# Moving the first head's maximum row, the last chunk's key parts and the last bias in a fused FFN, attention, FFN kernel

## What was changed

Four things move; no operation is added or left out.

- GpSimd: the split of the first head's maxima (`max_parts(0, 0)`) comes between the sum (`qk_sum`) and the rest (`qk_rest`) of the last chunk's k, and no longer waits for the last values (`v_ready`).
- TensorE: the first head's transpose is made ahead of half 4 instead of half 7 of the second head's maximum scores.
- ScalarE: `mrow_copy(0, 0)` comes ahead of the middle part of the last chunk's k; SyncE: `load_mrow(0, 0)` comes ahead of the six stores of the last chunk's k parts.
- VectorE: `add_bias` of the last chunk comes behind the maxima of all 64 heads instead of ahead of those of the second.

```diff
+FIRST_MT_AT = 4
...
-            store_parts(NCH // CPB - 1, 1)
+            store_parts(NCH // CPB - 1, 1, only=(0,))
             load_mrow(0, 0)
+            store_parts(NCH // CPB - 1, 1, only=(1,))
...
+            def qk_sum(c, w):
+                z = 2 * c + w
+                pool.wait_ge(rot_ready, z + 1)
+
+                at_least(pool, mid_ready, z - 1)
+                nc.gpsimd.tensor_tensor(qf[:, w, :], rot[:, w, 0, :], rot[:, w, 1, :], ALU.add).then_inc(rot_sum, 1)
+
+            def qk_rest(c, w):
+                z = 2 * c + w
+                pool.wait_ge(rot_sum, z + 1)
+                pool.wait_ge(hi_ready, z + 1)
+                nc.gpsimd.tensor_tensor(rest[:, w, :], qf[:, w, :], parts[:, w, 0, :], ALU.subtract).then_inc(rest_ready, 1)
+
+            def qk_lo(c, w):
+                z = 2 * c + w
+                pool.wait_ge(rest_ready, z + 1)
+                pool.wait_ge(mid_ready, z + 1)
+                nc.gpsimd.tensor_tensor(parts[:, w, 2, :], rest[:, w, :], parts[:, w, 1, :], ALU.subtract).then_inc(lo_ready, 1)
...
+            pool.wait_ge(stacks_ready, 1)
+            last_chunk = NCH - 1
+            qk_sum(last_chunk, 0)
+            qk_rest(last_chunk, 0)
+            qk_lo(last_chunk, 0)
+            qk_sum(last_chunk, 1)
+            max_parts(0, 0)
+            qk_rest(last_chunk, 1)
+            qk_lo(last_chunk, 1)
             pool.wait_ge(v_ready, NCH)
-            pool.wait_ge(stacks_ready, 1)
...
-            for w in range(2):
-                hi_part(NCH - 1, w)
-                mid_part(NCH - 1, w)
+            hi_part(NCH - 1, 0)
+            mid_part(NCH - 1, 0)
+            hi_part(NCH - 1, 1)
...
             mrow_copy(0, 0)
+            mid_part(NCH - 1, 1)
...
             for i in range(HALVES):
-                if i == MT_AT:
+                if i == FIRST_MT_AT:
                     max_transpose(0, 0, first=True)
                 max_scores(0, 1, i)
...
             keep_values(last_chunk, B - 1, 1)
-            add_bias(last_chunk)
-            dve.wait_ge(bias_added, NCH)
...
                 if u == 1:
                     invert_denominator(0)
 
+            add_bias(last_chunk)
+            dve.wait_ge(bias_added, NCH)
             norm_attention(0, 0)
```

More of the change, by code:

```diff
@@ L326, in _, with store_parts @@
                 sp.dma_start(where, weight).then_inc(w_loaded, 16)
-            def store_parts(r, u):
+            def store_parts(r, u, only=(0, 1)):
                 for w, stack, which in ((0, q_stack, Q_PARTS), (1, k_stack, K_PARTS)):
+                    if w not in only:
+                        continue
                     sp.wait_ge(lo_ready, 4 * r + 2 * u + w + 1)
@@ L472, in _, with split @@
             pool.wait_ge(stacks_ready, 1)
-            def split(r, u):
-                for w in range(2):
[L477 to L489, removed]
+            def qk_sum(c, w):
[13 more added lines that the diff above has]
+                nc.gpsimd.tensor_tensor(parts[:, w, 2, :], rest[:, w, :], parts[:, w, 1, :], ALU.subtract).then_inc(lo_ready, 1)
+            def split(c):
+                for w in range(2):
+                    qk_sum(c, w)
+                    qk_rest(c, w)
+                    qk_lo(c, w)
+            for u in range(CPB):
+                split(u)
+            with pool.Fori(1, NCH // CPB - 1) as r:
+                for u in range(CPB):
+                    split(CPB * r + u)
+            split(NCH - 2)
             PER = 4
@@ L517, in v_head @@
                                       .rearrange("p n k d -> p (n k) d")).then_inc(vh_ready, 1)
+            pool.wait_ge(stacks_ready, 1)
[7 more added lines that the diff above has]
+            qk_lo(last_chunk, 1)
             pool.wait_ge(v_ready, NCH)
-            pool.wait_ge(stacks_ready, 1)
             def head(r, u):
-                max_parts(r, u)
+                if not (isinstance(r, int) and r == 0 and u == 0):
+                    max_parts(r, u)
                 v_head(r, u)
```

## The computation

```python
x = x + 0.5 * ffn(layernorm(x))     # router: top 2 of 8 experts; each: (val * silu(gate)) @ W2
x = x + attention(layernorm(x))     # 16 heads of 8, rotary on q and k, softmax over 1024 keys
x = x + 0.5 * ffn(layernorm(x))     # the same ffn again

# attention, for each of 4 * 16 = 64 (batch, head) pairs
q, k, v = split((x @ qkv_w + qkv_b), 3)
q, k = rotary(q), rotary(k)
attn = softmax(q @ k.T * 8 ** -0.5) @ v
out = attn @ out_w + out_b
```

## The kernel as it stood

| what | value |
|---|---|
| time, median of 3 | 1324.37 us |
| time of the profiled execution | 1324.05 us |
| its span | 1322.1 us |
| granted TensorE clock, mean | 0.984 |
| TensorE matmuls busy | 1269.0 us (96%) |
| VectorE busy | 1112.9 us (84%) |
| ScalarE busy | 809.9 us (61%) |
| GpSimd busy | 143.4 us (11%) |

### One profiled run, no edit

How to read it: one execution, slowest core, us unless ns; L and a number is a source line. 1 busy time by engine, 2 the same in 40 slices (tenths; PEclk the granted TensorE clock), 3 DMA queues, 4 the chain that set the end, 5 groups by cost and what they waited for, 6 DMA issues and landing times.

```text
span 1322.1 us, 32042 instructions
## 1 busy us (share of the span) xinstructions
PE 1269.0 (96%) x10240; PEld 616.0 (47%) x10240; DVE 1112.9 (84%) x2306; ACT 809.9 (61%) x1540; POOL 143.4 (11%) x450
## 2 busy tenths in 40 slices
PE   6999999999889999999999999999999999999998
PEld 3666666667522222222222222222223776767776
DVE  7888867887789999999999999999994787777775
ACT  4433333333239999999999999999997333333332
POOL 1020122111221111111111111111110000000000
PEclk9999999999969999999999999999998999999999
DMA  7010111011211100101101011010010100000000
GB/s 207 1 30 19 49 49 48 12 37 49 67 54 32 42 31 31 40 30 39 32 30 40 31 31 40 30 40 31 31 54 14 35 27 27 27 27 21 13 9 9
DMA packets 52265, 48.49 MB, mean 37 GB/s; under 512 B 10080, under 2 KB 44768, under 8 KB 52192
## 3 DMA queue, kind: packets, MB, share of 16 engines
q1 hardware_dynamic: 52192, 47.61, 12.4%
HBM read 23.86 MB, written 23.33 MB: 36 GB/s over the span
## 4 chain that ended last, share of the span: by engine, by line
PE 89%; DVE 5%; issue 4%; ACT 1%; DVEq 0%; DMA 0%; ACTq 0%; SPq 0%
PE ps L765 23%; PE ps L906 22%; PE ps L893 21%; PE ps L752 16%; PE ps L722 2%; PE ps L864 1%; PE ps L742 1%; DVE X L1092 1%; PE ps L686 1%; PE ps L883 1%; PE ps L729 1%; ACT probs L661 1%; DVE mx L1235 1%; DVE act L1080 1%; PE ps L759 1%
## 5 line engine op out<-in xcount | busy, mean ns | idle before, releaser
L1235 DVE TENSOR_REDUCE mx<-ps 128x1 f32<-128x1024 f32 x512 | 591.7, 1217 | 35.9 <-PE ps L864 30.0
L661 ACT ACTIVATE probs<-ps 128x512 f32<-128x512 f32 x1024 | 562.4, 597 | 60.7 <-PE ps L893 42.6
L590 ACT ACTIVATE sg<-ps,unscale 128x512 f32<-128x512 f32 x256 | 173.8, 687 | 307.2 <-PE ps L765 283.0
L906 PE MATMUL ps<-probs,vh 128*32 128x256 f32 x4096 | 330.7, 395 | 16.9 <-issue 11.5
L893 PE MATMUL ps<-Q,K 51*128 51x512 bf16 x1024 | 333.3, 386 | 0.9 <-ACT probs L661 0.5
L864 PE MATMUL ps<-K,Q 48*128 48x512 bf16 x1008 | 327.1, 389 | 2.9 <-DVE mx L1235 2.5
L752 PEld LDWEIGHTS ps<-w,act 128*128 128x128 f32 x2048 | 247.9, 192 | 17.1
L752 PE MATMUL ps<-w,act 128*128 128x128 f32 x2048 | 249.0, 275 | 0.0
L1080 DVE SCALAR_TENSOR_TENSOR act<-ps,unscale,sg 128x512 f32<-128x512 f32 x256 | 183.3, 744 | 60.0 <-ACT sg L590 19.2
L765 PE MATMUL ps<-x_hi,w_hi 128*128 128x512 f16 x512 | 195.6, 382 | 9.9 <-DVE act L1080 6.4
L1092 DVE SCALAR_TENSOR_TENSOR X<-ps,rw,X 128x128 f32<-128x128 f32 (+1 forms) x512 | 143.9, 343 | 62.4 <-PE ps L752 61.8
(11 more groups left out here) (84 smaller groups left out, 608.9 us busy)
## 6 DMA issues: line engine op xcount, KB each, us to landing
o_parts<-ot SPq DMA_DIRECT2D x64, 128.0 KB, 1.9
q_stack<-parts SPq DMA_DIRECT2D x48, 128.0 KB, 2.3
k_stack<-parts SPq DMA_DIRECT2D x48, 128.0 KB, 2.3
Q<-q_stack SPq DMA_DIRECT2D x64, 96.0 KB, 2.3
K<-k_stack SPq DMA_DIRECT2D x64, 96.0 KB, 2.3
probs<-w_in SPq DMA_DIRECT2D x8, 256.0 KB, 4.3
att<-o_parts SPq DMA_DIRECT2D x16, 128.0 KB, 2.6
rden<-rdens SPq DMA_DIRECT2D x16, 128.0 KB, 2.5
```

The costliest lines, as they stand in the source:

```text
L590: nc.scalar.activation(sg[:, j, :], hid[2 * j], ACT.Silu, scale=unscale[:, e, 2 + j:3 + j]).then_inc(silu_done, 1)
L661: nc.scalar.activation(probs[:, kb % PSLOTS, j * CH:(j + 1) * CH], score[i], ACT.Exp, scale=SCALE).then_inc(probs_ready, 1)
L906: last = nc.tensor.matmul(opsum[VW * c:VW * (c + 1), :], vh[:, u % 2, kb, :], probs[:, kb % PSLOTS, c * QW:(c + 1) * QW], start=(kb == 0), ...
L1235: nc.vector.tensor_reduce(mx[:, u % 2, t:t + 1], pair.rearrange("p a b -> p (a b)"), AX_X, ALU.max).then_inc(max_read, 1)
```

## A guess before measuring

VectorE was taken to set the pace where the change acts: 1.53 + 0.23, less about 0.15, makes a gain of 1.6 us and a forecast of 1322.8 us, range 1320.8 to 1324.2, with the clock's return left open.

## Measured

The edit hardly moved the run time (-0.18%).

| | before | after |
|---|---|---|
| time, median of 22 runs each | 1323.94 us (1320.28 to 1325.71) | 1321.36 us (1318.90 to 1323.72) |
| ratio, with 95% interval | | 0.9982 [0.9976, 0.9988], or -2.4 us [-3.2, -1.6] |
| span of the profiled execution | 1322.1 us | 1320.6 us |
| granted clock, mean | 0.984 | 0.984 |

The changed kernel is faster by 0.18%. The chances used 0.2% as their bound, and the interval (0.12% to 0.24%) doesn't settle on which side of it the change lies. In the page's slices the granted clock is as before, slice by slice; the change is one of single microseconds in one slice of 33.

The account below looks back on a forecast made before the run.

Parts of the forecast that it names:

- The chances: Whole kernel: faster by over 0.2% (below 1321.7 us) 0.18, within 0.2% 0.78, slower by over 0.2% 0.04.
- 1.53 us of bias: Behind the last chunk's values: VectorE adds the bias for 1.53 us before the second head's maxima; the change removes this.
- 0.23 us of gap: Second head's later maxima: VectorE waits 0.23 us on TensorE, which stands at the first row's transpose; the change removes this.
- less 0.15: Second head's maxima: about 0.15 us deducted, an estimate, as the first pair of scores ends hardly before VectorE wants it.
- the row must move too or become the next limit: First head's maximum row: it left at 381.82, arriving just ahead of the key scores; split earlier, it should leave near 377.
- the return to 2.4 GHz moves with the work: First head: TensorE's return from 1.2 GHz, near 396 before, shifts with the work, so all 1.6 us stay.
- a return 3 us sooner still: First head: TensorE is back at 2.4 GHz 3 us sooner still, and about 2.9 us are won.
- price of 0.43 us: First head: each microsecond more at TensorE's low clock costs 12/28, or 0.43 us.
- the bias costs nothing behind the maxima: End of the heads: 1.2 to 1.5 us of bias fit into VectorE's 3.51 us of idle time before TensorE's projection.
- nobody waits for them: Last key parts: they come about 1.2 us later without a wait; the next head's load is wanted over 10 us later.

Follow-up runs that it names:

- fillers: Matmuls whose output nobody reads, added to the kernel before (1.0013 [1.0001, 1.0025]) and to the changed kernel (0.9972 [0.9951, 0.9993], against the kernel before).

## Review

### Why the prediction was right, and where its size came from

**The main cause.** The kernel was faster because VectorE no longer added the bias between the last values and the second head's maxima, and because, at the same time, the first head's maximum row stopped holding TensorE up. Together they brought the first key scores 1.72 us forward, from 12.74 to 11.02 us behind the first matmul of the last values; one chain (VectorE's reading, then TensorE's last maximum scores, then the key scores) sets that moment. The prediction summed 1.53 us of bias and 0.23 us of gap, less 0.15, to 1.6 us. That sum held within 0.12 us, and in its parts too: VectorE began the second head's maxima 1.40 us sooner (3.08 us behind the first matmul of the last values instead of 4.48; forecast 1.38), and from there to the first key scores it took 7.94 us instead of 8.26, 0.32 us less (forecast 0.23).

**Both parts are needed, and neither gives anything alone.** With only the bias moved, the first key scores came 10.67 us behind VectorE's addition to the last values, against 10.62 before, and the time was 0.9995 [0.9986, 1.0004] of before; with only the row moved, 10.63 us and 0.9996 [0.9987, 1.0005]. With both it was 8.91 us. The prediction said that the row must move too or become the next limit, which held, but it named one mechanism where there are two. It looked at the row's arrival. What stopped the bias alone was nearer: TensorE stood at the transpose in the middle of the second head's maximum scores, and VectorE had a gap of 1.67 us ahead of the fourth tile. The kernel before showed only 0.23 us of that gap, because the bias, 1.4 us on this path, hid the rest. Only with the transpose out of the way did the arrival show, as a wait of 0.78 us for the load, with the first key scores 9.90 us behind VectorE's addition. With the split early but the transpose in its old place it was 9.22 us: the early split brings most, the transpose's place 0.31 us.

**The clock: the mis-sized term.** The forecast was a gain of 1.6 us, from 1324.37 to 1322.8 us. The measured gain is 2.4 us [1.6, 3.2] by the ratio and 2.6 us by the medians (1323.94 to 1321.36 us); 0.4 us of the distance between 1322.8 and 1321.36 is the kernel before, whose median came out lower. The prediction took as its likeliest case that the return to 2.4 GHz moves with the work and adds nothing, and named a return 3 us sooner still, worth 2.9 us in all, as a possibility. In the profiled pair it lay about halfway: behind the first matmul of the values the return came at 20.5 us instead of 23.8, 3.3 us sooner, which is 1.6 us more than the 1.72 us of the work. At the prediction's price of 0.43 us for each, that adds 0.7 us to 1.72, or 2.4 us in all, and over the heads' stage the pair differs by 2.37 us. The interval of the medians' ratio holds 1.7 us alone as well.

Six kernels without fillers show the same split, one execution each: the three whose key scores came by 11.8 us had a mean clock of 0.66 from 370 to 400 us (20.4 us at 1.2 GHz), the three at 12.5 us and later 0.60 (24 us). But in the second FFN's first chunk the profiled execution after had 3 us more at the low clock than that before and lost 1.3 us; the kernel with the transpose at its old place had 0.86 there, as before, and a span of 1319.8 us. So part of what the clock gives is a matter of the single run.

How much of the gain is the clock's can be read roughly from the single executions, for each of which the mean granted clock is on record. At 0.984 the median was 1324.0 us before (27 executions) and 1322.8 us after (4); at 0.986 it was 1322.7 us (17) and 1321.4 us (8). So at an equal clock the change is worth 1.2 to 1.4 us, somewhat less than the 1.72 us at the key scores, and the rest of the 2.4 us goes with the clock: 7 of the 22 executions of the changed kernel had 0.987 or 0.988, and none of the 54 of the kernel before. That is a comparison of executions and not an experiment. The attempt to hold the clock up with extra matmuls doesn't size the share: in the kernel before the clock fell all the same and the extra matmuls then set the pace (1.0013 [1.0001, 1.0025] in time), and with the change the two kernels differed by 5.36 us over the heads' stage, more than either view allows.

The Trainium skill (TensorE: Matmul & The Clock Gate, "Part 1: The HAM clock gate") says that the default is the throttled clock, that activity releases it, and that the chip's watching runs free of the kernel's start. The traces fit this: the return came while TensorE was busy without a break (386 to 392 us with the change, 388 to 396 us before), and it lay 20.5 to 24.2 us behind the values' first matmul in the six kernels without fillers. What brings the clock down is less plain. In these six it fell within 0.4 us of that matmul, behind 2.13 us of idle time; but near 1010 us in the changed kernel it fell though TensorE's longest idle time in the 10 us before was 0.51 us.

**The end.** That the bias costs nothing behind the maxima was right: it took 0.88 us there, and 2.58 of the 3.51 us in which VectorE had waited for the projection were left. The predicted 1.2 to 1.5 us were too much, because the 1.53 us in its old place were not the operation's own time. GpSimd's `rest`, which reads SBUF, overlapped it; with that operation of 1.20 us wholly inside, the bias took 1.85 us. One of its four additions was held up each time (0.92 and 1.24 us), the others took 0.28 us. The Trainium skill (SBUF — State Buffer, "Who interferes with whom") says that a VectorE instruction with two SBUF inputs contends with a GpSimd instruction that reads SBUF. The trace agrees: 0.89 us with GpSimd idle (the first chunk's bias), 1.53 and 1.85 us with the overlap. At its new place the bias had only two short GpSimd operations of 128x8 beside it (0.27 and 0.19 us), and no delay is seen there.

**The key parts.** That nobody waits for them was right: their stores began 6.35 us behind the values instead of 5.68, about half of the 1.2 us expected, and no wait for them appears.

### What to carry to other kernels

A wait of 0.23 us in a trace can be the tip of one of 1.67 us: whatever delays the waiting engine (here the bias) hides it, so before a delay is taken off, ask of each operation behind it when its other input is ready. Two moves of which each alone measures as nothing (0.9995 and 0.9996) can be worth 0.18% together, so a null result for one is no reason to drop the pair. Two traces should be compared from an event behind any stretch whose clock differs: 0.28 us of faster values looked like a gain of 0.23 us by the bias alone. In a stretch where TensorE is at its low clock, a small shift of work can be joined by an uncertain gift or loss by the clock (0.7 us won in the first head here, 1.3 us lost in the second FFN); put it in the range, not in the sum.

### What the runs showed of the hardware

- Four additions of 128x128 from and to SBUF on VectorE took 0.89 us with GpSimd idle, 0.88 us beside two GpSimd operations of 128x8, 1.53 us with GpSimd's subtraction of 128x512 over part of them, and 1.85 us with it wholly inside. The delay fell on one of the four: 0.92 and 1.24 us instead of 0.28.
- The time at 1.2 GHz between 370 and 400 us took only two values over six kernels, about 20.5 and 23.9 us (one execution each), though the first key scores came from 11.02 to 12.75 us behind the values.
- Extra matmuls in the gaps did not keep TensorE at 2.4 GHz. In the kernel before, with 9 of them ahead of the last values, 10 ahead of the third tile of the second head and 2 ahead of each later one, the clock fell near 379.1 us instead of 372.3, and they cost more than they gave. In the changed kernel, with 5 in place of 10, it fell near 380.4 us and no cost is seen.
